# Transformer turns reordered: transposes one turn later, feed-forward one turn later, projections behind the values, the residual sum beside the scores

## What was changed

`turn(n)` leaves the end of turn n and stands behind `scores(n+1)` of the next turn, on PE and ACT; the last one follows the loop. `attend` always stands behind `norm`, but for c3. The tail moves: `outer` goes as one piece to the end of turn c0; `centre` goes from the end of c0 to c1, behind `scores`; `hidden` and the GELUs go from c1 to c2, behind `scores`; `out_` goes to the end of c2. `project(n+2)` is now done in c1 too. In c3 each half of the values now follows other work: `project(n+1)`, `attend`, first half, `norm`, `project(n+2)`, second half. On DVE `rotate_own(n+2)` is done at the end of turn n, `normalise` ahead of `output`, `scale` between `rotate_swapped` and `normalise` in c1, the gates at the start of c2, `add_attention` at the end of c0 and `add_ffn` at the end of c2. On SP `swap(n+1)` and `swap(n+2)` of c3 both stand ahead of `shift_values`. No instruction and no DMA is added or taken out. `pieces` follows the new PE order (not shown).

```diff
@@ -712,10 +712,13 @@
             if count > 0:
...
+        def near(n):
+
+            return n % CH == CH - 1 and (n + 1) % PAIRS > 0
+
         def ahead(n):
-            u, c = divmod(n, CH)
-            return n % PAIRS + 2 < PAIRS and c != CH - 2 and not (u % UNITS and c == 1)
+            return n % PAIRS + 2 < PAIRS and n % CH != CH - 2
...
@@ -822,12 +826,12 @@
                 swap(first + 1)
...
                     u, c = divmod(n, CH)
-                    if c == CH - 1 and n < last or u % UNITS and c == CH - 2:
+                    if near(n):
                         swap(n + 1)
-                    if c == CH - 1 and n < last:
-                        shift_values(u + 1)
                     if ahead(n):
                         swap(n + 2)
+                    if near(n):
+                        shift_values(u + 1)
...
@@ -869,8 +873,8 @@
                     u, c = divmod(n, CH)
...
                     need(pe, self.rot_done, 3 * n - 2)
-                    if c == 3:
-                        need(pe, self.u_done, HC * u if u % UNITS else 0)
+                    if c == 0 and n % PAIRS and (u - 1) % UNITS:
+                        pe.wait_ge(self.u_done, HC * (u - 1))
                     for j in range(2):
...
@@ -952,7 +956,7 @@
                 def hidden(u, i):
...
                         b = self.PROJ
-                        pe.wait_ge(self.rot_done, 3 * min(CH * u + CH + 2, (k + 1) * PAIRS - 1) + 1)
+                        pe.wait_ge(self.rot_done, 3 * min(CH * u + CH + 3, (k + 1) * PAIRS - 1) + 1)
                     else:
...
@@ -981,37 +985,36 @@
                 project(first + 1)
...
                     u, c = divmod(n, CH)
-                    tail, more = u % UNITS > 0, c == CH - 1 and n < last
+                    tail = u % UNITS > 0
                     scores(n)
-                    late = more or tail and c == CH - 2
-                    if tail and c == 0:
-                        outer(u - 1, 0)
+                    if n > first:
+                        turn(n - 1)
+                    if tail and c == 1:
+                        centre(u - 1)
+                    if tail and c == 2:
+                        for i in range(3):
+                            hidden(u - 1, i)
+                    if near(n):
+                        project(n + 1)
+                        attend(n)
+                        values(u + 1, 0)
+                        norm(n + 1)
+                        project(n + 2)
+                        values(u + 1, 1)
+                        continue
+                    if n < last:
+                        norm(n + 1)
                     if tail and c == 1:
                         variance(u - 1)
-                    if late:
-                        project(n + 1)
-                    if more:
-                        values(u + 1, 0)
-                    if late:
-                        attend(n)
-                    if n < last:
-                        norm(n + 1)
-                    if not late:
-                        attend(n)
-                    if tail and c == 0:
-                        outer(u - 1, 1)
-                    if tail and c == 1:
-                        for i in range(3):
-                            hidden(u - 1, i)
-                    if tail and c == 2:
-                        out_(u - 1)
-                    if more:
-                        values(u + 1, 1)
+                    attend(n)
                     if ahead(n):
...
                     if tail and c == 0:
-                        centre(u - 1)
-                    turn(n)
+                        outer(u - 1, 0)
+                        outer(u - 1, 1)
+                    if tail and c == 2:
+                        out_(u - 1)
+                turn(last)
                 u = last // CH
...
@@ -1087,25 +1090,28 @@
                 evacuate(first + 1)
...
                     u, c = divmod(n, CH)
-                    tail, more = u % UNITS > 0, c == CH - 1 and n < last
+                    tail = u % UNITS > 0
                     exps(n)
+                    if n > first:
+                        turned(n - 1)
+                    if tail and c == 1:
+                        square_centred(u - 1)
+                    if tail and c == 2:
+                        gelus(u - 1)
+                    if near(n):
+                        evacuate(n + 1)
+                        values(u + 1, 0)
+                        inverse_norm(n + 1)
+                        evacuate(n + 2)
+                        values(u + 1, 1)
+                        continue
+                    if n < last:
+                        inverse_norm(n + 1)
                     if tail and c == 1:
                         inverse_deviation(u - 1)
-                    if more or tail and c == CH - 2:
-                        evacuate(n + 1)
-                    if more:
-                        values(u + 1, 0)
-                    if n < last:
-                        inverse_norm(n + 1)
-                    if more:
-                        values(u + 1, 1)
-                    if tail and c == 1:
-                        gelus(u - 1)
                     if ahead(n):
                         evacuate(n + 2)
-                    if tail and c == 0:
-                        square_centred(u - 1)
-                    turned(n)
+                turned(last)
                 u = last // CH
...
@@ -1202,25 +1208,27 @@
                 rotate_own(first)
...
                 normalise(first)
+                rotate_own(first + 1)
                 for n in range(first, last + 1):
...
                     tail = u % UNITS > 0
-                    if n < last:
+                    if near(n):
                         rotate_own(n + 1)
-                    if tail and c == 1:
-                        scale(u - 1)
-                    if c >= CH - 2:
                         output(n)
+                    if tail and c == 2:
+                        for j in (2, 0, 1):
+                            gate_hidden(u - 1, j)
                     if n < last:
                         rotate_swapped(n + 1)
+                        if tail and c == 1:
+                            scale(u - 1)
                         normalise(n + 1)
-                    if c < CH - 2:
+                    if not near(n):
                         output(n)
+                    if n + 2 <= last and c != CH - 2:
+                        rotate_own(n + 2)
                     if tail and c == 0:
                         add_attention(u - 1)
-                    if tail and c == 1:
-                        for j in (2, 0, 1):
-                            gate_hidden(u - 1, j)
                     if tail and c == 2:
...
                 u = last // CH
```

More of the change, by code:

```diff
@@ L747, in pieces @@
                     u, c = divmod(n, CH)
-                    tail, more = u % UNITS > 0, c == CH - 1 and n < last
+                    tail = u % UNITS > 0
+                    if n > first:
+                        yield "turn", n - 1, 0
+                    if tail and c == 1:
+                        yield "mean", u - 1, 0
+                    if tail and c == 2:
+                        yield "hid", u - 1, 0
+                        yield "hid", u - 1, 1
+                    yield "o", n, 0
+                    if near(n):
+                        yield "v", u + 1, 0
+                        yield "v", u + 1, 1
                     if tail and c == 0:
                         yield "wo", u - 1, 0
-                    if more:
-                        yield "v", u + 1, 0
-                    yield "o", n, 0
-                    if tail and c == 0:
-                        yield "mean", u - 1, 0
-                    if tail and c == 1:
-                        yield "hid", u - 1, 0
-                        yield "hid", u - 1, 1
                     if tail and c == 2:
                         yield "out", u - 1, 0
-                    if more:
-                        yield "v", u + 1, 1
-                    yield "turn", n, 0
+                yield "turn", last, 0
                 u = last // CH
```

## What the kernel has to compute

```python
h = shift_token(x)                          # half of the features come from the token before
q, k, v = split(h @ wqkv)                   # 8 heads of 64
q = l2norm(q) * qs;  k = l2norm(k) * ksc
q, k = rotary_xpos(q, k)
o = local_attention(q, k, v)                # windows of 64, each sees itself and the one before
x = x + o @ wo
h = shift_token(x);  h = (h - mu) / sqrt(var + 1e-05) * lg + lb
a, g = split(h @ w1 + b1)
x = x + (a * gelu(g)) @ w2 + b2
```

## The kernel as it stood

| | |
|---|---|
| median of the runs | 1217.66 us (1216.72 to 1218.6) |
| the profiled execution | 1215.3 us; span of its slowest core, 7: 1213.5 us |
| spans of all cores | 1197.1 to 1213.5 us |
| busy share of the span | PE 82%, PEld 41%, DVE 50%, ACT 45%, POOL 10% |
| mean granted TensorE clock | 0.920 on core 7 |
| chain that ended last | PE 58%, DVE 17%, ACT 7%, DMA 6%, issue 5%, SP's queue 5% |

### Its profile

How to read it: one execution, slowest core, us unless ns; L and a number is a source line. 1 busy time by engine, 2 the same in 40 slices (tenths; PEclk the granted TensorE clock), 3 DMA queues, 4 the chain that set the end, 5 groups by cost and what they waited for, 6 DMA issues and landing times.

```text
span 1213.5 us, 14904 instructions; the slowest of 8 cores (1197.1 to 1213.5 us)
## 1 busy us (share of the span) xinstructions
PE 990.6 (82%) x5785; PEld 495.4 (41%) x5785; DVE 610.3 (50%) x901; ACT 548.1 (45%) x745; POOL 124.6 (10%) x101
## 2 busy tenths in 40 slices
PE   5679766879788668878888766799999996599996
PEld 2336423434334223333434333462222222288885
DVE  1659645345454331544445433388888823533441
ACT  2423225555555223554555532116766682345452
POOL 1147732000000040000000003000000002200000
PEclk8879988889898978898989888899999998789999
DMA  6200033303131000322303102740000002200000
GB/s 201 72 1 1 1 95 80 75 18 84 35 75 31 1 14 9 84 57 49 83 19 88 27 9 69 131 68 1 1 1 1 1 1 79 40 1 1 1 1 7
DMA packets 19608, 48.97 MB, mean 40 GB/s; under 512 B 5209, under 2 KB 11793, under 8 KB 17681
## 3 DMA queue, kind: packets, MB, share of 16 engines
q1 hardware_dynamic: 19538, 48.01, 16.8%
HBM read 21.46 MB, written 1.72 MB: 19 GB/s over the span
## 4 chain that ended last, share of the span: by engine, by line
PE 58%; DVE 17%; ACT 7%; DMA 6%; issue 5%; SPq 5%; POOL 2%; POOLq 0%; DVEq 0%; ACTq 0%
PE ps L1913 5%; PE ps L1414 4%; PE ps L1883 4%; PE ps L1438 4%; PE ps L1900 4%; PE ps L961 4%; DMA xw<-xs 3%; SPq L808 3%; PE ps L876 3%; PE ps L898 3%; DVE ab L1141 2%; DVE ab L1138 2%; PE ps L885 2%; PE ps L1855 2%; PE ps L400 2%
## 5 line engine op out<-in xcount | busy, mean ns | idle before, releaser
L2040 DVE TENSOR_REDUCE ra_mx<-ps 128x1 f32<-128x512 f32 x256 | 162.1, 685 | 46.6 <-PE ps L1883 46.6
L1985 ACT ACTIVATE ra_pt<-ps 128x1024 f32<-128x1024 f32 x128 | 123.7, 1022 | 42.9 <-PE ps L1900 42.8
L1883 PE MATMUL ps<-ra_ks,ra_qs 72*128 72x512 bf16 x256 | 91.1, 387 | 7.1 <-DMA ra_ks<-parts 6.3
L1900 PE MATMUL ps<-ra_qs,ra_ks 73*128 73x512 bf16 x256 | 75.6, 380 | 4.7 <-ACT ra_pt L1985 4.5
L1130 DVE TENSOR_TENSOR ab<-ps,rot 128x1024 f32<-128x1024 f32 x32 | 39.2, 1225 | 77.6 <-ACT xs L1040 43.1
L885 PE MATMUL ps<-sq,headw 64*64 64x512 f32 x256 | 65.4, 630 | 14.2 <-ACT pt L1055 8.5
L961 PE MATMUL ps<-xcf,wl 128*128 128x512 f32 x96 | 58.1, 758 | 17.8 <-DVE otok L1158 12.1
L876 PE MATMUL ps<-hA,wl 128*128 128x512 f32 x128 | 63.6, 620 | 6.4 <-DVE nT L203 6.4
L1913 PE MATMUL ps<-ra_pt,ra_vc 128*32 128x512 f32 x512 | 68.2, 605 | 0.6 <-ACT ra_pt L1985 0.6
L1138 DVE TENSOR_TENSOR ab<-xw,rot 128x1024 f32<-128x1024 f32 x32 | 39.5, 1236 | 56.9 <-DMA xw<-xs 56.9
L1048 ACT ACTIVATE ps<-ps,cols 128x1024 f32<-128x1024 f32 x32 | 34.8, 1088 | 61.7 <-PE ps L885 61.7
(11 more groups left out here) (266 smaller groups left out, 1822.1 us busy)
## 6 DMA issues: line engine op xcount, KB each, us to landing
xw<-xs SPq DMA_DIRECT2D x128, 128.0 KB, 2.3
vs<-va SPq DMA_DIRECT2D x8, 520.0 KB, 4.5
rot<-in_rot SPq DMA_DIRECT2D x2, 2048.0 KB, 17.1
wl<-in_wl SPq DMA_DIRECT2D x2, 1606.5 KB, 15.9
vs<-va SPq DMA_DIRECT2D x8, 390.0 KB, 5.9
ra_qs<-parts SPq DMA_DIRECT2D x12, 192.0 KB
parts<-ra_pc SPq DMA_DIRECT2D x6, 256.0 KB, 2.2
cm_w<-in_cm_w SPq DMA_DIRECT2D x1, 1536.0 KB, 8.1
```

The lines of the kernel that those rows point to most:

```text
L1883: pe.matmul(bank[b], self.qs[0:self.TERMS, u, h, q0:q0 + P], self.ks[0:self.TERMS, u, h, a * GW:(a + 1) * GW], start=True, stop=True)\
L1900: mm = pe.matmul(bank[h], self.ks[0:self.TERMS + 1, u, h, j * P:(j + 1) * P], self.qs[0:self.TERMS + 1, u, h, half * GW:(half + 1) * GW], ...
L1985: a.activation(self.pt[:, e % 4, :, :], ps[:, 2 * pair:2 * pair + 2, :], ACT.Exp, scale=float(RD) ** -0.5)\
L2040: v.tensor_reduce(self.mx2[:, z % 2, k:k + 1], bank[self.at("row", r)], AX_X, ALU.max).then_inc(self.max_done, 1)
```

## Forecast, written ahead of the run

PE idles some 38 us in each loop through waits, with half clock behind them. Gains and losses by turn sum to 17.4 us a call, 34.8 for two, less 2.4: 32 us, giving 1186 in a range of 1162 to 1208.

## Timing with the edit

Run time went down by 2.4%.

The changed kernel takes 1185.35 us in the median against 1215.21 before (ten executions, where the forecast had two); the ratio is 0.9764, with an interval of 0.9736 to 0.9791. That is 28.7 us less. The forecast was 1186, 32 us less than its 1217.66, in a range of 1162 to 1208. The time of the profiled execution is 1184.86 us, its span 1183.1, on core 3.

What follows compares the result with a forecast made beforehand.

Steps and rivals of the forecast that it cites:

- The three waits of PE that were named: Transposes wait 1.49 us for DVE's division, `centre` 3.21 for the residual sum's copies, second part of `hidden` 2.01 for the division.
- Part 1: Transposes one turn later: first unit gains 6.0 us (turns 0 and 1 1.35 each, turn 2 2.24, turn 3 1.1).
- Part 2: Turn c1 without hidden matmuls and their wait: 11.0 us against 16.11, gain 5.1.
- Part 3: Turn c2 with the hidden matmuls, bound by PE: 13.2 plus 0.9 for half clock, 14.1 against 12.68, loss 1.4.
- Part 4: Turn c3, first projection waiting for `add_ffn` and its copies: 13.3 us, loss 0.6.
- Part 5: Shift behind both swaps holds `attend` in c0 until 8.4 us; c0 16.1 against 16.62, gain 0.5.
- The clock's term: In c0, half clock behind PE's wait for the shift, 1.2 us for what falls on work.
- the rival of a late shift: Shift behind the swaps lands 3.1 us late in six c0 turns: 13 us gained, 1204; chance 0.17.
- the slower case: Shift behind the swaps stretched to 16.8 us instead of 7.16: 58 us over six turns, 1244; chance 0.06.
- that of a shift that does not hold `attend`: c0 ends at 11.3 us and its half clock goes too: 29 us more gained, 1157; chance 0.08.
- The 2.4 taken off for a shorter second loop: In the sum over two calls, 2.4 us subtracted from 34.8 because the second loop was already shorter.
- the two half-clock stretches a unit: Sign: two such stretches bear out the clock's share, 2.1 us a unit; none or longer ones move the result.

Runs made afterwards that it cites:

- e1: Changed kernel with two extra copies of the next projection's matmuls on PE ahead of `attend` in c0; ratio 0.9725 to the kernel before.
- e2: Changed kernel with `attend` as the last piece of c0, behind work that does not need the shift; ratio 0.9536 to the kernel before.
- e5: e2 with one extra copy of the matmuls of `project(n+2)` in c1, filling PE's idle time; ratio 0.9465, 1148.98 to 1152.41 us in three executions.
- e7: e5 with two extra matmuls behind `attend` in turn 2 of a call's first unit; ratio 0.9550.
- e8: e2 with the deviation's Ln and Exp between the Ln and Exp of the inverse norm on ACT in c1; ratio 0.9535.
- e9: e8 with c3's first projection ahead of the transposes and `add_ffn` ahead of the division on DVE in c2; ratio 0.9571.
- e4: Kernel before the change with only the transposes moved one turn later; ratio 0.9991, no gain.

## Looking back

### Why the prediction was right, and where it was not

**Bounds and waits.** The three waits of PE that were named are gone as said: the transposes', `centre`'s, and that of `hidden`. DVE's wait for the swap in c0 fell from 5.1 to 1.8 us in the mean. PE is busy 162.66 us of 190.03 in a loop, 0.86, against 0.82 of 208.96 in the earlier trace rows.

**Part 1.** Turns 0 and 1 gained 1.31 each in the mean, forecast 1.35; turn 2 gained 1.9, forecast 2.2. Turn 3 of the first unit was mis-sized: 14.77 in the mean against the 14.0 forecast, because half clock behind turn 2's idle end costs 1.8 (14.8 with it, 13.0 with that end filled), where 0.9 was taken. Its mean before was 14.31, not the 15.12 of the one turn that the sum used, so it lost 0.5 instead of gaining 1.1. As a part by itself the transposes bring nothing (0.9991). The prediction priced them in the new order alone; that they need the tail's and the projections' new places is argued and not shown.

**Part 2.** c1: 10.97, forecast 11.0. Undoing it takes all of the gain.

**Part 3.** c2: 13.04, forecast 13.2 and 0.9 for the clock. The 13.2 holds, 12.9 where no half clock came. The 0.9 is the step that failed, as the idle end of c1 (2.02 us in the mean, forecast 2.4) brought half clock in 3 of 48 turns only. As soon as PE no longer idles for the shift in c0, the same end of c1 brings it in 27 of 48 turns or more, and such a turn costs 1.6, which is 0.9 in the mean of e1 and e2. So the size was not wrong, but when it is paid.

**Part 4.** c3: 13.39, forecast 13.3.

**Part 5.** `attend` starts 8.38 after the mask in the mean, forecast 8.4; the shift takes 7.14, taken as 7.16. The clock's term failed in the other direction: `attend` and the projection together take 4.97 in the mean, and 2.90 in e1, where PE is busy ahead of them. That is 2.1 for half clock, where 1.2 was taken. So c0 takes 16.95 against 16.1 forecast; and its mean before was 16.31, not the 16.62 of the one turn that the sum used. It lost 0.6 instead of gaining 0.5. By the order of descriptors that the Trainium skill states (DMA: Bandwidth & Descriptors, Two DMAs through the same engine are not ordered) the prediction let a late shift stand as a rival; it did not come. The first DMA of a shift lands 4.5 to 4.7 us after its issue both before the change and, behind the swaps, after it. With that the rival of a late shift and the slower case are out; that of a shift that does not hold `attend` too, by the row of 3.71.

**Sum.** A call gained 14.6 us instead of 17.4: c0 gave 3.4 less than forecast, the first unit 1.9 less, c1 0.5 less, and c2 3.2 more. The misses are the clock's share in c0, c2 and turn 3, and bases taken from single turns that lay 0.2 to 0.8 above the means. The 2.4 taken off for a shorter second loop had no ground in the means either: over eight cores the loops before take 206.1 and 206.3 us. And of the two half-clock stretches a unit that were to bear out the clock's share, only the one in c0 came as a rule. The way and the rough size come from the mechanisms of c1, c2 and c3, as forecast. That 1185.35 lies within 1 us of 1186 is luck: the misses partly cancel, and the median before came out 2.4 us lower with ten executions than with the two that the forecast started from.

### What to carry to other kernels

Price each turn by the chain that ends it, not by busy shares: moving a tail pays where that chain was waiting (c1), and the same move of transposes pays nothing where they stand ahead of the chain's first matmul. When an order leaves PE standing for a DMA, look first for work in the same turn that does not need it. Removing one idle time can hand its half clock on to the next one, as c0 did to c2 here, so fill or shorten them together, and check the slowest core, not the mean one.

### What the runs showed of the hardware that was not expected

Half clock moved from turn to turn. PE's idle time ahead of c2 is 1.96 to 2.19 us in four kernels alike. Half clock followed it in 3 of 48 turns of the changed kernel, whose c0 has a long idle time; in 27 of 48 with attend last and with the busy wait, and in 39 of 48 with the values early, where PE idles little or not at all in c0 for the shift. With 0.24 to 0.48 us of idle time (e5) no turn had it. What in the turns before decides it stays open.

And in some profiled executions two neighbouring cores were granted 0.81 together, for up to 159 us at a stretch in the transformer, while the other two cores of their die never show that clock; in e9, core 0 kept full clock with PE busy 0.92 of the same length. Three of these kernels are those with the fewest idle times (e7, e8, e9), but e4, which takes as long as the kernel before, shows it too, for 119 us on cores 2 and 3. What decides which cores get it, and whether denser work makes it more frequent, stays open: the kernel with c1 filled issues more matmuls and had three executions of 1149 to 1152 us beside the one of 1170.
